# Computing the normalised rows of X on GpSimd, behind the power, instead of on VectorE

**Profile.** How to read it: one execution, slowest core, us unless ns; L and a number is a source line. 1 busy time by engine, 2 the same in 40 slices (tenths; PEclk the granted TensorE clock), 3 DMA queues, 4 the chain that set the end, 5 groups by cost and what they waited for, 6 DMA issues and landing times.

```text
span 493.8 us, 14429 instructions; the slowest of 8 cores (481.4 to 493.8 us)
## 1 busy us (share of the span) xinstructions
PE 420.8 (85%) x5550; PEld 324.6 (66%) x5550; DVE 276.2 (56%) x930; ACT 206.5 (42%) x519; POOL 96.7 (20%) x170
## 2 busy tenths in 40 slices
PE   2589987977789979879999998999898679998986
PEld 1357766766667757669989895566566536665766
DVE  5757877545758878752434225355555352576642
ACT  1324544343435535245665553233334412334344
POOL 4411242112212241010001011003311211114110
PEclk9999989888869989899999999589789955899889
DMA  6453644603412221000001011103110111122100
GB/s 148 106 140 87 147 102 124 212 1 75 108 33 62 56 50 35 3 2 1 1 1 34 7 29 33 32 4 66 33 35 1 28 39 33 33 45 55 35 1 23
DMA packets 59183, 25.44 MB, mean 52 GB/s; under 512 B 50283, under 2 KB 56684, under 8 KB 59116
## 3 DMA queue, kind: packets, MB, share of 16 engines
q1 hardware_dynamic: 59116, 24.52, 21.1%
HBM read 10.08 MB, written 0.26 MB: 21 GB/s over the span
## 4 chain that ended last, share of the span: by engine, by line
issue 64%; PE 16%; POOL 14%; DVE 3%; ACT 2%; DMA 1%; POOLq 0%; SPq 0%; ACTq 0%; DVEq 0%
POOL PARTS L435 4%; POOL RSTD L411 4%; POOL XB L427 3%; PE OB L1037 2%; POOL PT L430 2%; PE T L1011 2%; PE S L999 2%; PE OB L1070 1%; PE S L980 1%; PE T L1016 1%; PE T L980 1%; PE A L961 1%; DMA COL<-cols 1%; DVE NEGM L528 1%; PE A L939 1%
## 5 line engine op out<-in xcount | busy, mean ns | idle before, releaser
L813 ACT ACTIVATE PT<-T 77x512 f32<-77x512 f32 (+1 forms) x144 | 82.1, 593 | 110.5 <-PE T L1016 108.4
L528 DVE TENSOR_REDUCE NEGM<-S 128x4 f32<-128x308 f32 (+1 forms) x144 | 85.6, 610 | 9.0 <-PE S L999 8.0
L411 POOL TENSOR_TENSOR RSTD<-VE,NHALF 128x1 f32<-128x1 f32 x55 | 30.1, 548 | 204.6 <-DVE VE L473 204.6
L535 DVE RECIPROCAL REC<-OB 128x128 f32<-128x128 f32 x36 | 34.5, 957 | 46.7 <-PE OB L1037 46.7
L1011 PE MATMUL T<-QKS 64*128 64x128 bf16 (+1 forms) x576 | 58.1, 234 | 2.7 <-ACT PT L813 1.9
L999 PE MATMUL S<-QKS 64*128 64x128 bf16 (+1 forms) x576 | 51.7, 228 | 9.1 <-DVE NEGM L528 5.9
L435 POOL TENSOR_TENSOR PARTS<-QK,PARTS 128x256 bf16<-128x256 f32 x36 | 24.1, 669 | 177.4 <-ACT PARTS L849 177.4
L1016 PE MATMUL T<-MT,PICK 64*128 64x128 bf16 (+1 forms) x576 | 56.2, 229 | 0.0
L999 PEld LDWEIGHTS S<-QKS 64*128 64x128 bf16 x576 | 29.7, 103 | 34.9 <-issue 18.0
L1037 PE MATMUL OB<-PT,ONES 128*32 128x128 f32 x1152 | 50.8, 316 | 0.0
L1011 PEld LDWEIGHTS T<-QKS 64*128 64x128 bf16 (+1 forms) x576 | 37.9, 109 | 19.0 <-issue 11.2
(11 more groups left out here) (131 smaller groups left out, 601.0 us busy)
## 6 DMA issues: line engine op xcount, KB each, us to landing
QKS<-PARTS SPq DMA_DIRECT2D x216, 64.0 KB, 2.1
W<-weights SPq DMA_DIRECT2D x14, 512.0 KB, 4.9
ROW<-rows SPq DMA_DIRECT2D x1, 896.0 KB, 6.7
W<-weights SPq DMA_DIRECT2D x3, 256.0 KB, 3.8
X<-x SPq DMA_DIRECT2D x1, 320.0 KB, 3.1
TILE<-tiles SPq DMA_DIRECT2D x1, 320.0 KB, 3.3
out<-X SPq DMA_DIRECT2D x4, 64.0 KB, 1.6
CX<-ctx SPq DMA_DIRECT2D x1, 192.5 KB
```

The costliest lines, as they stand in the source:

```text
L411: nc.gpsimd.tensor_tensor(RSTD[:, p:p + 1], VE[:, p:p + 1], NHALF[:, :], ALU.pow).then_inc(sem["x_rstd"], 1)
L528: nc.vector.tensor_reduce(NEGM[:, it.n % 2, u % 2, u // 2:HH:2], S_BANK[u % 2][:, 0:4 * it.keys].rearrange("p (h k) -> p h k", h=4), AX.X, ...
L535: nc.vector.reciprocal(REC[:, :], O_BANK[:, 0:S]).then_inc(sem["rec_ready"], 1)
L813: nc.scalar.activation(PT[0:it.keys, it.n % 2, 4 * u:4 * u + 4, :].rearrange("p h s -> p (h s)"), T_BANK[u % 2][0:it.keys, :], ACT.Exp, sc ...
```

**Old kernel.**

- time, median of 3 runs: 492.77 us (492.65 to 497.9)
- time of the profiled execution: 495.69 us
- span of its slowest core, core 2 (the others 481.4 to 490.7): 493.8 us
- TensorE (PE) busy: 420.8 us, 85%
- VectorE (DVE) busy: 276.2 us, 56%
- ScalarE (ACT) busy: 206.5 us, 42%
- GpSimd (POOL) busy: 96.7 us, 20%
- mean granted TensorE clock, core 2: 0.907

**Task.**

```python
def ln32(x, scale, bias):
    mean = jnp.mean(x32, axis=-1, keepdims=True)
    var = jnp.mean(jnp.square(x32 - mean), axis=-1, keepdims=True)
    y = (x32 - mean) * jax.lax.rsqrt(var + EPS) * scale + bias
...
x = x + attention(ln(x), ln(x) or context, ...)
x = x + feed_forward(ln(x), ...)
```

**Modification.** The instruction that computes XN goes from VectorE's program to GpSimd's, right behind the power that makes RSTD and ahead of the addition for XB. Its operands and its operation are the same, and it waits for the same two things: the power of its item, and the transpose that read this buffer of XN two items before. VectorE's function `normalise` and its two calls are gone.

```diff
@@ block.gpsimd, for it in normalised_in(n) @@
                     nc.gpsimd.tensor_tensor(RSTD[:, p:p + 1], VE[:, p:p + 1], NHALF[:, :], ALU.pow).then_inc(sem["x_rstd"], 1)
+                    wait(pool, *all_to("xT_psum", it.n - 2))
+                    wait(pool, *all_to("x_rstd", it.n))
+                    nc.gpsimd.tensor_scalar(XN[:, p, :], X[:, it.slot, :], MV[:, p, 0:1], RSTD[:, p:p + 1],
+                                            ALU.subtract, ALU.mult).then_inc(sem["x_normed"], 1)
@@ block.vector @@
-            def normalise(it):
-                p = it.n % 2
-                wait(dve, *all_to("x_rstd", it.n))
-                wait(dve, *all_to("xT_psum", it.n - 2))
-                nc.vector.tensor_scalar(XN[:, p, :], X[:, it.slot, :], MV[:, p, 0:1], RSTD[:, p:p + 1],
-                                        ALU.subtract, ALU.mult).then_inc(sem["x_normed"], 1)
@@ the steps up to 0, behind the moments @@
-                    for it in fresh:
-                        normalise(it)
@@ the steps from 1, behind row_max(far, 0) @@
-                if n > 0 and new:
-                    normalise(new)
```

**Outcome.** New time over old: 1.022, so slower.

The changed kernel takes 502.73 us (median of 4 runs, 501.6 to 504.02), the kernel before 494.04 us in the same runs. The ratio is 1.022, with a 95% interval of 1.0168 to 1.0272: slower by about 2%, where 489 us had been forecast.

What follows compares the result with a forecast made beforehand. TensorE, busy for 85% of the span, was taken to bound the kernel. Savings of 2 us in attention steps and 2 us in gated steps gave 492.8 - 4 = 488.8 us, predicted as 489 us, range 483 to 496 us.

Steps and rivals of the forecast that it cites:

- the price of XN on GpSimd: Every step: 0.45 us plus 0.05 us wait, XN 0.50 us behind the power; saves about 0.05 us in some 35 attention steps.
- what a late XN costs: At transposes TensorE waits for: a 0.7 us GpSimd instruction makes each of about 40 come 0.2 us later.
- the slower outcome: Strongest way to the other side: GpSimd instruction of 0.7 us, 492.8 + 8 - 2 = 499 us.
- The gain in the gated steps: Five gated steps: VectorE's products for PT, right behind XN, start earlier; 0.4 us each gives 2 us.
- VectorE was relieved: VectorE gets back 0.34 to 0.47 us a step; in attention steps the next row maximum starts earlier, mostly ahead of need.
- the later addition for XB: On GpSimd, behind XN: XB comes half a microsecond later, long before it is read.
- slower by over 1%: Whole kernel: outcome slower by over 1%, given a chance of 0.14.

**Why the prediction was wrong.**

**The main cause.** XN on GpSimd comes later than on VectorE, by 0.4 us in an attention step and by 0.6 us in the expert part, and at the beginning of the expert part this lets TensorE's granted clock fall towards 0.5, its lower level of 1.2 GHz. Between 205 and 240 us the granted clock was 0.97 to 1.00 on all cores before and 0.61 to 0.87 after; on one core a stretch of the same work took 16.0 us instead of 10.5. With XN of the five expert items alone put back on VectorE the kernel took 492.87 us instead of 502.73; with these five alone on GpSimd it took 504.56 us. With small products that nobody reads put on TensorE while it waits for those five, the clock there was 0.95 to 1.00 again and the time 494.34 us (ratio to the kernel before 1.010 instead of 1.022), though XN came as late behind its power as in the changed kernel. The Trainium skill, "TensorE: Matmul & The Clock Gate", Part 1, says that the chip gates TensorE's clock by how busy it has been recently; by that rule, the trace with the filling products agrees.

The time from the first to the fifth transpose of the expert part, mean and range of the eight cores in one execution of each kernel, with the mean span:

| kernel | stretch, us | mean span, us |
|---|---|---|
| before the change | 30.2 (29.8 to 31.4) | 486.9 |
| all of XN on GpSimd (the change) | 39.1 (35.8 to 40.6) | 495.2 |
| only the expert part's five on GpSimd | 39.0 (37.1 to 41.6) | 496.8 |
| all but these five on GpSimd | 34.7 (33.5 to 35.8) | 486.8 |
| the change, with filling products | 33.5 (32.6 to 35.5) | 487.2 |
| the change, XN cut to 32 columns | 37.6 (36.6 to 37.7) | 484.6 |
| all on VectorE, the five 0.27 us later | 33.2 (30.4 to 38.2) | 487.8 |
| all on VectorE, useless work on GpSimd | 30.9 (29.8 to 33.4) | 481.2 |

**The step that failed first: the price of XN on GpSimd.** The prediction took 0.45 us, from the addition of the same size with two inputs (0.454 us), and 0.05 us for the wait on its own power. It measured 0.80 and 0.18 us. XN ended 0.98 us behind the power instead of 0.50, and so later than on VectorE (0.56 us), not earlier. With XN cut to 32 of its columns the instruction took 0.479 us and the kernel 492.16 us, mostly because TensorE was idle for some 8 us less; its clock in the expert part stayed low. The Trainium skill, "GPSIMD Engine Reference", Engine selection, calls one-input operations on GpSimd roughly line-rate and two-input ones about 2x slower than VectorE. Here the one-input instruction with two scalars a row took 0.80 us on GpSimd and 0.34 us on VectorE, and the two-input addition 0.454 us on GpSimd: for this one-input instruction the trace does not agree, and the measurement decides.

**The step that failed second: what a late XN costs.** The prediction gave the slower outcome as 0.2 us for each of 40 transposes, 8 us less 2, and 499 us. The time it gave is near the 502.73 us measured, but by luck, for the account is wrong: a late XN was to cost its own wait and nothing more, and TensorE's idle time was 73.0 us before and after on the slowest cores. The 8.3 us are busy time, the same 5550 products at a lower clock. The prediction had no term for the clock.

**The gain in the gated steps was over-counted.** The prediction took 0.4 us in each of five gated steps, 2 us. The 0.4 us came from one wait of 0.80 us for PT. The group of products that it stands before waited for nothing else in the whole span before the change, so 0.8 us was all there was to save; that group is now idle for 0.1 us.

**A gain was overlooked.** In six steps XN had run on VectorE while GpSimd cleared PT for 1.8 us, and took 1.67 to 2.21 us instead of 0.33 to 0.47; in two of them TensorE waited 1.36 and 1.77 us. On GpSimd XN stands ahead of the clearing, and in these two steps TensorE waits 0.59 and 0.27 us. That gain offsets the waits that the later XN adds elsewhere: the steps with the first four clearings took 6.7 us less on the mean of the cores, and those between them 6.2 us more. The Trainium skill, "SBUF — State Buffer", Who interferes with whom, describes a port pair that GpSimd shares with some of VectorE's instructions and that one of them holds for a whole instruction. The steps with the clearing agree with that rule; in an attention step before the change XN took 0.34 us although it began 0.25 us into GpSimd's addition of 0.46 us, so there the trace does not show such a block.

**What was right.** VectorE was relieved (busy 276.2 to 250.5 us), and the later addition for XB hurt nobody: TensorE's waits behind it were 1.8 us before and 1.7 us after. GpSimd's load is no matter either: with 44.1 us of useless work of the same kind the time was 490.79 us, though that work also moved the clearing of PT out of XN's way, which gains time of itself. The chance given to slower by over 1%, 0.14, was too small: it rested on one unmeasured price, and the nearest row had another kind of instruction.

**What stays open.** That lateness alone is enough was shown on VectorE: a further 0.27 us on these five gave 497.7 us, but only three of eight cores lost their clock. What decides it on a core, and why the expert part is the place, isn't settled. With its five back on VectorE and the other 50 on GpSimd the clock there was still 0.81 to 0.91, and the stretch still took 4.6 us longer than before, on the mean; that kernel is as fast as the one before because it gains elsewhere. What lowers the clock in it was not found.

**What to carry to other kernels.**

A delay of some tenths of a microsecond on the way to TensorE can cost many times itself when TensorE's clock falls behind it, as in the expert part here: compare TensorE's busy time and granted clock before and after, not the waits alone. When the idle time is unchanged and the busy time has grown, look in windows for the stretch where the clock fell. A time that comes back in an experiment does not say that its cause was taken away: compare stretch by stretch, as losses and gains of several microseconds can cancel. An instruction is priced only by a row of its own kind on that engine; another with more inputs can be the cheaper one.

**What the runs showed of the hardware.**

- On GpSimd a subtraction and multiplication by two scalars a row, 128x128 fp32, took 0.80 us, and 128x32 took 0.479 us: (0.800 - 0.479) / 96 = 3.3 ns a column. An addition of two such tiles took 0.454 us. VectorE took 0.33 to 0.47 us for the former where GpSimd was not clearing PT.
- GpSimd lost 0.18 us between its power and the instruction that waited for it on the same engine.
- VectorE's XN, beside a 1.8 us clearing on GpSimd, ended within 0.1 us of the clearing's end in the two steps shown. In one of them its recorded start was 0.32 us ahead of the clearing's.
- The granted clock of one stretch differs between cores that run the same program at the same time, and their spans differ with it: 487.3 us at 0.87 to 502.1 us at 0.61.
